# Folding a norm's scale and shift into the next matrix, a later vector setup, and two more PSUM banks for the last experts

## The chip, the cores and the metric

The kernel runs on one core of one Trainium2 chip, as one program. The metric is the device time of one execution in microseconds (us), taken as the median of several runs; lower is better.

## What is computed

The reference takes `x` and a context, both 8 x 256 x 128 (fp32), and adds four parts to `x` in turn, each behind a LayerNorm and scaled with the tanh of a gate:

```python
x = x + tanh(g_xattn[0]) * softmax_attention(layernorm(x), ctx)      # 16 heads of 8
x = x + tanh(g_ffn[0])   * local_transformer(layernorm(x))           # 2 layers
x = x + tanh(g_xattn[1]) * causal_linear_attention(layernorm(x), ctx)
x = x + tanh(g_ffn[1])   * experts(layernorm(x))                     # 32 experts of 64, top 8, one shared
```

A layer of the local transformer is window attention (8 heads of 64, window 64) and a feed-forward part, which the change touches:

```python
h = (h - mu) / jnp.sqrt(var + 1e-05) * lg + lb      # lg, lb: 128 values per layer
h = h @ w1 + b1                                     # 128 -> 2 x 341
a, g = jnp.split(h, 2, axis=-1)
h = a * jax.nn.gelu(g, approximate=False)
x = x + h @ w2 + b2
```

## The kernel before

The eight sequences are worked through in four turns (`TURNS`) of two (`NB`), here called pairs; a turn is `front`, `attention`, `local`, `linear`, and then the experts of this turn are filled in, step by step (`fill`, `step`), between the attention instructions of the next turn. Behind the last turn there is no next one, so its experts run by themselves: this is the tail. The program is written by hand, one function body for each engine (`block.tensor`, `block.vector`, `block.scalar`, `block.gpsimd`, `block.sync`), with semaphores between them; each engine works off its instructions in the order in which the text gives them. Features lie on the 128 partitions, the 512 tokens of a pair along the free axis, in two halves (`cols(b)`) of one sequence each. PSUM is eight banks of 128 x 512 fp32.

*Setup.* Small vectors (biases, scales) are loaded as rows of one tile `vrow` by DMAs that ScalarE issues, turned by TensorE (L630) and copied to the columns of `vcol` (L1520). Behind this VectorE splits a row of biases into three bf16 parts and forms `vhalf`, `bdg` and `bog` (L1526 to L1545), which completes the semaphore `s_setup`. TensorE waits for it before it turns the first inputs (L667), centres them (L643), forms their variance (L647) and projects the context (L689). VectorE splits the projected keys (L1563 to L1569) into bf16 parts and copies those into a stack (L1584). GpSimd multiplies the rotation tables (L539 to L542), clears the stack's tail (L551) and the padded values (L555).

*Feed-forward norm, 4 pairs x 2 layers x 2 sequences.* VectorE multiplies the centred values in PSUM with the inverse deviation (L1559, `normal`) and then takes them times `lg` plus `lb`, in place (L1809), which raises `s_l_affine`. TensorE waits for that and forms the hidden layer (L1044) in three chunks (`HCH`: 128, 128 and 85 columns of each half of `w_1`); ScalarE takes the gelu of one half with the bias of `vcol` (L1418), VectorE multiplies the other (L1828), and TensorE contracts with `w_2` (L1051). In layer 1, GpSimd meanwhile forms the outer products of keys and values for the linear attention, four instructions (L594), as soon as sequence 1's attention output is added.

*Experts.* `step(k)` on TensorE gives for each pair of experts a gate matmul into bank 2 (L1143), an up matmul into bank 1 (L1150) and the down matmul of the pair before, accumulated in bank 0 (L1154, the last one L1157). ScalarE takes the tanh of the gate (L1471), VectorE forms the weighted gate (L1949), its product with 1 + tanh (L1957) and the hidden product with up (L1963). Gate n waits until tanh and weighted gate n-1 have read bank 2, up n until hidden product n-1 has read bank 1:

```python
if n >= 1:
    pe.wait_ge(s_e_hidden, of(s_e_hidden, n))
...
mm(bank[1][0:m, :], w, nT[:, :], start=True, stop=True).then_inc(s_e_up, 1)
```

`kept_awake` (L683) gives matmuls whose results nobody reads.

## Time and profile before

| | us |
|---|---|
| median of 3 runs (lowest, highest) | 1260.35 (1258.11, 1261.5) |
| the profiled execution's own time | 1257.01 |
| its span in the profile | 1255.2 |
| busy: TensorE matmuls | 1063.4 (85%) |
| busy: VectorE | 758.0 (60%) |
| busy: ScalarE | 544.6 (43%) |
| busy: GpSimd | 229.9 (18%) |

In the profile PE is TensorE's matmuls, PEld its weight loads, DVE is VectorE, ACT ScalarE, POOL GpSimd, SP the engine that issues most DMAs. An fp32 matmul shows as two PE instructions. PEclk is TensorE's granted clock as a share of 2.4 GHz; its two levels are 0.5 (1.2 GHz) and 1. "L1044" is line 1044 of the kernel; where an idle time stands in brackets, its releaser follows. The rows named in the prediction stand in a section of their own.

### The profile page before, as it was taken

To read this page: it belongs to the slowest core of one execution; us is meant where nothing else is said; L and a number is where in the kernel's file an instruction comes from. 1 tells how busy PE (TensorE), PEld (TensorE's weight loads), DVE (VectorE), ACT (ScalarE), POOL (GpSimd) and SP (SyncE) were. 2 spreads that over 40 slices of the span, in tenths; PEclk is the share of its full clock that TensorE was granted. 3 is DMA by queue.
4 is the path that set the end of the run, shared out by engine and by line. 5 is a ranking of instruction groups with operands and counts; after the bars stand their busy time and mean duration, and the time that the engine had idled before them with its cause. 6 is when DMAs were issued, how large, how long until landed. Compare 5 with 4: busy or idle time off the path is not lost.

```text
span 1255.2 us, 17685 instructions
## 1 busy us (share of the span) xinstructions
PE 1063.4 (85%) x6722; PEld 614.0 (49%) x6722; DVE 758.0 (60%) x1569; ACT 544.6 (43%) x1060; POOL 229.9 (18%) x248
## 2 busy tenths in 40 slices
PE   3888888888998888888899888888889888888888
PEld 3445646544343564654343466564534346556422
DVE  3747375366855738446775655736576574663566
ACT  3464454433444355434253446442435344635221
POOL 4014031220002305022000322312100050322100
PEclk9899999999999999999999999999999999999999
DMA  8120000001121000000012000000111200000021
GB/s 239 38 36 1 1 1 1 1 1 37 61 54 32 1 2 1 1 1 24 30 53 51 26 1 1 2 1 0 36 35 52 42 1 1 1 1 1 1 94 51
DMA packets 60868, 31.72 MB, mean 25 GB/s; under 512 B 38189, under 2 KB 51184, under 8 KB 60784
## 3 DMA queue, kind: packets, MB, share of 16 engines
q1 hardware_dynamic: 59684, 30.42, 9.0%
q8 instruction: 54, 0.88, 0.3%
q10 hardware_dynamic: 972, 0.16, 0.1%
q14 instruction: 30, 0.25, 0.1%
q0 software_dynamic: 128, 0.01, 0.0%
HBM read 28.02 MB, written 2.36 MB: 24 GB/s over the span
## 4 chain that ended last, share of the span: by engine, by line
PE 63%; DVE 21%; ACT 10%; issue 4%; DMA 1%; ACTq 1%; DVEq 0%; SPq 0%
PE bank L1150 4%; PE bank L1044 4%; PE bank L971 4%; PE bank L1143 4%; PE bank L871 4%; PE bank L683 3%; PE bank L957 3%; PE bank L1154 3%; PE bank L931 3%; PE bank L789 3%; PE bank L1002 2%; DVE mx L1758 2%; PE bank L972 2%; PE bank L643 2%; PE bank L774 2%
## 5 line engine op out<-in xcount | busy, mean ns | idle before, releaser
L580 POOL TENSOR_TENSOR arena<-arena,rot 128x256 f32<-128x256 f32 x64 | 53.0, 827 | 580.2 <-ACT arena L1346 580.2
L683 PE MATMUL bank<-cf 128*128 128x512 f32 x222 | 112.2, 615 | 4.7 <-ACT lq L1277 4.7
L871 PE MATMUL bank<-w_qkv,hT 128*128 128x512 f32 x192 | 88.7, 601 | 7.8 <-DVE hT L1655 5.1
L1298 ACT ACTIVATE PT<-bank 128x512 f32<-128x512 f32 x128 | 69.5, 594 | 58.8 <-PE bank L774 58.5
L1949 DVE SCALAR_TENSOR_TENSOR arena<-bank,vcol,wb 128x512 f32<-128x512 f32 x64 | 48.1, 751 | 75.6 <-ACT arena L1471 55.0
L1471 ACT ACTIVATE arena<-bank,vhalf 128x512 f32<-128x512 f32 (+1 forms) x68 | 46.7, 687 | 101.3 <-PE bank L1143 101.3
L1629 DVE TENSOR_REDUCE mx<-bank 128x2 f32<-128x512 f32 x128 | 81.7, 683 | 10.8 <-PE bank L746 10.6
L1403 ACT ACTIVATE PT<-bank 128x320 f32<-128x320 f32 x128 | 48.9, 433 | 64.8 <-PE bank L957 64.8
L1150 PE MATMUL bank<-nT,w_u 128*128 128x512 f32 x128 | 72.2, 646 | 4.5 <-DVE arena L1963 4.5
L1758 DVE TENSOR_REDUCE mx<-bank 128x2 f32<-128x384 f32 (+1 forms) x96 | 53.2, 597 | 33.9 <-PE bank L931 33.9
L1771 DVE RECIPROCAL rsum<-bank 128x4 f32<-128x4 f32 x64 | 11.5, 180 | 99.6 <-PE bank L985 98.8
L1143 PE MATMUL bank<-nT,w_g 128*128 128x512 f32 x128 | 70.5, 633 | 0.3 <-DVE arena L1949 0.3
L1346 ACT ACTIVATE arena<-bank 128x512 f32<-128x512 f32 x64 | 37.8, 591 | 75.7 <-PE bank L871 75.6
L971 PE MATMUL bank<-PT,lv 128*65 128x192 f32 x256 | 65.4, 337 | 5.5 <-ACT PT L1403 5.5
L1044 PE MATMUL bank<-nT,w 128*128 128x256 f32 (+1 forms) x192 | 53.4, 419 | 19.2 <-DVE nT L1809 19.2
L1590 DVE TENSOR_TENSOR arena<-arena,qk_in 128x512 f32<-128x512 f32 x64 | 49.8, 819 | 22.8 <-ACT qk_in L1333 22.8
L1154 PE MATMUL bank<-arena,w_d 128*128 128x512 f32 x120 | 61.7, 596 | 0.0
L871 PEld LDWEIGHTS bank<-w_qkv,hT 128*128 128x128 f32 x192 | 34.9, 189 | 52.0 <-issue 47.5
L594 POOL TENSOR_TENSOR arena<-kv_c 128x1024 f32<-128x1024 f32 x16 | 30.9, 1963 | 152.2 <-DVE hT L1655 152.2
L582 POOL TENSOR_TENSOR arena<-arena,rot 128x256 f32<-128x256 f32 x64 | 55.5, 867 | 0.0
L683 PEld LDWEIGHTS bank<-cf 128*128 128x128 f32 x222 | 39.5, 198 | 31.4 <-issue 24.6
L1963 DVE SCALAR_TENSOR_TENSOR arena<-bank,vcol,arena 128x512 f32<-128x512 f32 (+1 forms) x68 | 51.0, 751 | 2.4
(231 smaller groups left out, 2199.9 us busy)
## 6 DMA issues: line engine op xcount, KB each, us to landing
wb<-w_dram SPq DMA_DIRECT2D x128, 128.0 KB, 2.9
w_qkv<-in_L_ffn_wqkv SPq DMA_DIRECT2D x2, 768.0 KB
x_tok<-in_x SPq DMA_DIRECT2D x4, 256.0 KB, 3.0
c_tok<-in_ctx SPq DMA_DIRECT2D x4, 256.0 KB, 3.9
order_dram<-att SPq DMA_DIRECT2D x16, 64.0 KB, 4.1
x_tok<-order_dram SPq DMA_DIRECT2D x8, 128.0 KB, 2.0
out<-o_out SPq DMA_DIRECT2D x4, 256.0 KB, 2.3
w<-in_L_ffn_w SPq DMA_DIRECT2D x2, 341.0 KB
```

What stands on the lines that cost most here:

```text
L580: nc.gpsimd.tensor_tensor(qk_s[:, m, :, 0:h2], qk[:, m, :, h2:LD], tab[:, :, 0:h2].to_broadcast([128, LH, h2]), ALU.mult)
L582: nc.gpsimd.tensor_tensor(qk_s[:, m, :, h2:LD], qk[:, m, :, 0:h2], tab[:, :, h2:LD].to_broadcast([128, LH, h2]), ALU.mult)\
L683: mm(bank[to][:, :], mean, cf[:, 0:512], start=True, stop=True)
L871: mm(bank[proj[n % 6]][:, :], hT[:, :, :].rearrange("p b n -> p (b n)")[:, 128 * t:128 * t + 128], w_qkv[:, l, INNER * part:INNER * part + ...
L971: mm(o[:, 0:192], lv[:, TPB * bb, h, :], P[:, 0:192], start=True, stop=True)
L1044: last = mm(bank[ffb[b][c]][0:w, N * half:N * half + N], w_1[:, l, at:at + w], nT[:, cols(b)], start=True, stop=True)
L1143: mm(bank[2][0:m, :], w, nT[:, :], start=True, stop=True).then_inc(s_e_gate, 1)
L1150: mm(bank[1][0:m, :], w, nT[:, :], start=True, stop=True).then_inc(s_e_up, 1)
L1154: mm(bank[0][:, :], w_d[:, n - 2, :], hm[:, (n - 1) % 2, :], start=False, stop=False).then_inc(s_e_down, 1)
L1298: A(PT[:, n % 4, :, :].rearrange("p a b -> p (a b)"), bank[5 + n % 2][:, :], ACT.Exp, scale=float(DH) ** -0.5).then_inc(s_a_exp, 1)
L1629: V.tensor_reduce(mx[:, t, 8 * e + 2 * pp:8 * e + 2 * pp + 2], bank[3 + e][:, :].rearrange("p (a k) -> p a k", a=2), AX_X, ALU.max).then_i ...
L1758: V.tensor_reduce(mx[:, TPB * bb + t, h0:min(h0 + 2 * per, H):2], bank[mring[n % 4]][:, 0:w * per].rearrange("p (h k) -> p h k", h=per), A ...
```

## The change

Three things.

1. The norm's multiply-add goes. In the first pair, TensorE multiplies `w_1` with the shifts `lb` (twelve one-column matmuls, `shifts_contracted`, in step 2 of the attention), VectorE adds the results to the biases in `vcol` (`shifts_added`, in step 6), and GpSimd scales the rows of `w_1` with `lg`, in place. The hidden layer then waits for the norm's product itself.
2. The turn of the vectors, VectorE's chain behind it and the gates' tanh come after the first pair's input turns and norm, and with them the waits for `s_setup`.
3. In the last pair's experts, gate matmuls alternate between banks 2 and 6, up matmuls between 1 and 5; the down matmul gets a wait of its own.

```diff
@@ GpSimd, pair_turn, behind the minimum of kf
+                if i == 0:
+                    pool.wait_ge(s_shifts_contracted, 1)
+                    for l in range(LAYERS):
+                        last = nc.gpsimd.tensor_scalar(w_1[:, l, :], w_1[:, l, :], vcol[:, V_LG + l:V_LG + l + 1], None, ALU.mult)
+                    last.then_inc(s_scales_folded, 1)
@@ TensorE, setup
-            pe.wait_ge(s_bias_vectors, 16 * len(bias_loads))
-            tr(bank[1][:, 0:V_ALL], vrow[:, :], ident[0:V_ALL, 0:V_ALL]).then_inc(s_setup_turned, 1)
-            pe.wait_ge(s_setup, SET)
+            def vectors_turned():
+
+                pe.wait_ge(s_bias_vectors, 16 * len(bias_loads))
+                tr(bank[1][:, 0:V_ALL], vrow[:, :], ident[0:V_ALL, 0:V_ALL]).then_inc(s_setup_turned, 1)
...
             turns[0]["var_inputs"]()
+            vectors_turned()
+            pe.wait_ge(s_setup, SET)
@@ TensorE, attention, between scores_A(8 + s) and value_A(s - 1)
+                        if s == 2 and not before:
+                            shifts_contracted()
...
+                def shifts_contracted():
+
+                    pe.wait_ge(s_local_weights, 16 * len(local_loads))
+                    pe.wait_ge(s_setup, SET)
+                    for c, (c0, w) in enumerate(HCH):
+                        for l in range(LAYERS):
+                            for half in range(2):
+                                at = half * HID + c0
+                                last = mm(bank[0][0:w, b1_column(l, half, c) - V_B1:b1_column(l, half, c) - V_B1 + 1],
+                                          w_1[:, l, at:at + w], vcol[:, V_LB + l:V_LB + l + 1], start=True, stop=True)
+                    last.then_inc(s_shifts_contracted, 1)
@@ TensorE, local
-                        pe.wait_ge(s_l_affine, of(s_l_affine, NB * l + 1))
+                        pe.wait_ge(s_scales_folded, 1)
+                        pe.wait_ge(s_normal, of(s_normal, NB * (2 + l) + 1))
                         hidden(0, 0)
...
-                        pe.wait_ge(s_l_affine, of(s_l_affine, NB * l + 2))
+                        pe.wait_ge(s_normal, of(s_normal, NB * (2 + l) + 2))
@@ TensorE, step (gates, ups = ((2, 6), (1, 5)) in the last turn, else ((2,), (1,)))
-                        if n >= 1:
-                            pe.wait_ge(s_e_tanh, of(s_e_tanh, n))
-                            pe.wait_ge(s_e_gate_weighted, of(s_e_gate_weighted, n))
+                        if n >= len(gates):
+                            pe.wait_ge(s_e_tanh, of(s_e_tanh, n + 1 - len(gates)))
+                            pe.wait_ge(s_e_gate_weighted, of(s_e_gate_weighted, n + 1 - len(gates)))
...
-                        if n >= 1:
-                            pe.wait_ge(s_e_hidden, of(s_e_hidden, n))
+                        if n >= len(ups):
+                            pe.wait_ge(s_e_hidden, of(s_e_hidden, n + 1 - len(ups)))
...
-                        mm(bank[1][0:m, :], w, nT[:, :], start=True, stop=True).then_inc(s_e_up, 1)
+                        mm(bank[ups[n % len(ups)]][0:m, :], w, nT[:, :], start=True, stop=True).then_inc(s_e_up, 1)
+                    if k % 2 and n >= 1 and len(ups) > 1:
+                        pe.wait_ge(s_e_hidden, of(s_e_hidden, n))
@@ ScalarE, behind the first norm
+            act.wait_ge(s_bias_vectors, 16 * len(bias_loads))
+            A(tg[:, :], gate[:, :], ACT.Tanh).then_inc(s_gates, 1)
+            act.wait_ge(s_setup, SET)
...
+                if i == 0:
+                    act.wait_ge(s_shifts_added, len(HCH))
                 turns[i]["local"]()
@@ VectorE
             turns[0]["inputs_streamed"]()
+            vectors_set_up()
...
+                def shifts_added():
+
+                    dve.wait_ge(s_shifts_contracted, 1)
+                    for c, (c0, w) in enumerate(HCH):
+                        v, n = b1_column(0, 0, c), 2 * LAYERS
+                        V.tensor_tensor(vcol[0:w, v:v + n], vcol[0:w, v:v + n], bank[0][0:w, v - V_B1:v - V_B1 + n],
+                                        ALU.add).then_inc(s_shifts_added, 1)
+                    dve.wait_ge(s_shifts_added, len(HCH))
...
+                        if s == 6 and not before:
+                            shifts_added()
...
                             normal(2 + l, b, 4 - 3 * b, nT)
-                            dve.wait_ge(s_normal, of(s_normal, NB * (2 + l) + b + 1))
-                            V.tensor_scalar(nT[:, cols(b)], nT[:, cols(b)], vcol[:, V_LG + l:V_LG + l + 1],
-                                            vcol[:, V_LB + l:V_LB + l + 1], ALU.mult, ALU.add).then_inc(s_l_affine, 1)
```

`vectors_set_up` holds VectorE's instructions of the setup from L1519 on, unchanged and in their order; the two waits and the tanh that ScalarE gets behind the first norm stood ahead of it.

How the instructions move, at two places. The first is TensorE at the start of the program: `w_raw` lies in `arena`, and the row of 54 columns is the turn of the vectors. Before:

```order
L627 MATMUL bank<-cf,arena 128x128 x2
L630 MATMUL bank<-cf,arena 128x54 [waits s_bias_vectors]
L667 MATMUL bank<-cf,x_tok 128x128 [waits s_loaded,s_setup]
L667 MATMUL bank<-cf,x_tok 128x128 x3
L667 MATMUL bank<-cf,c_tok 128x128 x4
L643 MATMUL bank<-xT,cf 128x256 [waits s_stream]
L643 MATMUL bank<-xT,cf 128x256 [waits s_stream,s_context_out]
L647 MATMUL bank<-arena,cf 128x256 [waits s_squared] x2
L689 MATMUL bank<-w_a,cT 128x128 x8
```

With the change:

```order
L633 MATMUL bank<-cf,arena 128x128 x2
L677 MATMUL bank<-cf,x_tok 128x128 [waits s_loaded]
L677 MATMUL bank<-cf,x_tok 128x128 x3
L677 MATMUL bank<-cf,c_tok 128x128 x4
L653 MATMUL bank<-xT,cf 128x256 [waits s_stream]
L653 MATMUL bank<-xT,cf 128x256 [waits s_stream,s_context_out]
L657 MATMUL bank<-arena,cf 128x256 [waits s_squared] x2
L639 MATMUL bank<-cf,arena 128x54 [waits s_bias_vectors]
L699 MATMUL bank<-w_a,cT 128x128 [waits s_setup]
L699 MATMUL bank<-w_a,cT 128x128 x7
```

The turn of the vectors has moved from ahead of the input turns to behind the variance, and the wait for `s_setup` from the input turns to the projection. The second place is TensorE in the tail, from the first pair of experts on. Before:

```order
L1143 MATMUL bank<-nT,w_g 128x512 [waits s_e_gate_weighted,s_e_tanh]
L1150 MATMUL bank<-nT,w_u 128x512 [waits s_e_hidden]
L1152 MATMUL bank<-arena,w_ds 128x512
L1143 MATMUL bank<-nT,w_g 128x512 [waits s_e_gate_weighted,s_e_tanh]
L1150 MATMUL bank<-nT,w_u 128x512 [waits s_e_hidden]
L1154 MATMUL bank<-arena,w_d 128x512
```

With the change:

```order
L1168 MATMUL bank<-nT,w_g 128x512 [waits s_normal]
L1175 MATMUL bank<-nT,w_u 128x512 [waits s_logits_exp]
L1179 MATMUL bank<-arena,w_ds 128x512 [waits s_e_hidden]
L1168 MATMUL bank<-nT,w_g 128x512 [waits s_e_gate_weighted,s_e_tanh]
L1175 MATMUL bank<-nT,w_u 128x512 [waits s_e_hidden]
L1181 MATMUL bank<-arena,w_d 128x512 [waits s_e_hidden]
```

The order of the matmuls is the same; the down matmul has a wait that it had not, and the counts that gate and up wait for are one lower.

## Rows read from the trace of the kernel before

**Rows 1.** Waits (engine, line waited for: us in total, times, longest us).

```profile
PE bank L1044 <- DVE nT L1809: 19.2, 16, 2.5
```

**Rows 2.** The multiply-add's line: durations ns min/median/max, first and last start.

```profile
L1809 DVE TENSOR_SCALAR nT<-nT,vcol x16: 411/414/1871, 150.6 to 1151.9; 128x256 f32<-128x256 f32 x16
```

**Rows 3.** Timeline (start us, us), fourth pair, layer 1, sequence 0.

```profile
1141.44 0.41 DVE L1809 TENSOR_SCALAR nT<-nT,vcol 128x256 f32<-128x256 f32 x1
1141.91 1.13 PE L1044 MATMUL bank<-nT,w 128*128 128x256 f32 x4 [0.61 <-DVE nT L1809]
```

**Rows 4.** Timeline, fourth pair, layer 1, sequence 1.

```profile
1147.81 7.73 POOL L594 TENSOR_TENSOR arena<-kv_c 128x1024 f32<-128x1024 f32 x4 [38.08 <-DVE hT L1655]
1151.86 1.87 DVE L1809 TENSOR_SCALAR nT<-nT,vcol 128x256 f32<-128x256 f32 x1
1153.78 4.54 PE L1044 MATMUL bank<-nT,w 128*128 128x256 f32 x12 [2.51 <-DVE nT L1809]
1154.16 1.66 DVE L1718 SCALAR_TENSOR_TENSOR xT<-fT,tg,xT 128x256 f32<-128x256 f32 x1
1159.88 1.46 PE L1051 MATMUL bank<-arena,w 128*128 128x256 f32 x6
```

**Rows 5.** Timeline, third pair, layer 1, sequence 1.

```profile
848.72 2.86 PE L1044 MATMUL bank<-nT,w 128*128 128x256 f32 x12 [2.51 <-DVE nT L1809]
853.13 1.46 PE L1051 MATMUL bank<-arena,w 128*128 128x256 f32 x6
```

**Rows 6.** Windows (busy us by engine, granted clock, DMA), hidden layer, pairs two, three.

```profile
542.60:547.30 4.70, 4.63 (x13) 3.48 (x14) 3.04 (x5) 0.99 (x3) 2.56 (x2) 0.64 0.00 0
848.60:853.30 4.70, 4.58 (x17) 3.17 (x18) 3.48 (x6) 2.62 (x4) 2.60 (x2) 1.00 0.00 0
```

**Rows 7.** The setup: context's DMA (second row: issue to landing), then the timeline.

```profile
L436 SPq DMA_DIRECT2D c_tok<-in_ctx x1: 507/507/507, 3.0 to 3.0; - x1
DMA to landing us min/median/max: 4.3/4.3/4.3
8.15 1.28 ACT L1217 ACT_TABLE_LOAD   x1 [8.15 <-issue]
11.13 0.35 PE L630 MATMUL bank<-cf,arena 54*128 54x54 f32 x1 [4.29 <-DMA qksc<-in_L_ffn_k_scale]
15.81 1.11 PE L667 MATMUL bank<-cf,x_tok 128*128 128x128 f32 x4 [4.33 <-DVE bog L1545]
19.52 1.81 POOL L555 MEMSET arena<- 128x2048 f32 x1
21.17 1.95 PE L689 MATMUL bank<-w_a,cT 128*128 128x128 f32 x16
23.71 0.43 DVE L1567 CAST arena<-arena 128x512 bf16<-128x512 f32 x1
```

**Rows 8.** Timeline: narrow matmuls' weight loads, GpSimd's multiply; clock of 56 to 58.

```profile
30.00 1.83 PEld L722 LDWEIGHTS bank<-w_a,arena 128*128 128x128 f32 x8
43.88 1.51 POOL L573 TENSOR_SCALAR arena<-kv_c 128x512 f32<-128x512 f32 x1 [22.28 <-ACT kv_c L1287]
1190.41 0.52 PEld L1129 LDWEIGHTS bank<-w_r,nT 128*128 128x128 f32 x4 [0.62 <-DVE nT L1559]
56.00:58.00 2.00, 2.00 (x32) 1.17 (x32) 1.05 (x2) 1.09 (x2) 0.00 (x0) 0.50 0.00 0
```

**Rows 9.** Timeline, the last experts.

```profile
1205.81 1.02 PE L1154 MATMUL bank<-arena,w_d 128*128 128x512 f32 x2
1206.66 1.02 PE L1143 MATMUL bank<-nT,w_g 128*128 128x512 f32 x2
1210.01 0.75 DVE L1963 SCALAR_TENSOR_TENSOR arena<-bank,vcol,arena 128x512 f32<-128x512 f32 x1
1242.51 1.02 PE L1143 MATMUL bank<-nT,w_g 128*128 128x512 f32 x2
1249.47 1.13 PE L1157 MATMUL bank<-arena,w_d 128*128 128x512 f32 x2 [0.82 <-DVE arena L1963]
```

More of the change, by code:

```diff
@@ L639, in of @@
                     return PER_TURN[s.num] * i + n
+                gates, ups = ((2, 6), (1, 5)) if i + 1 == TURNS else ((2,), (1,))
                 def centre_pe(src, b, to, ready, count):
@@ L1215, in _ @@
                 act.dma_start(dst, src).then_inc(s_bias_vectors, 16)
-            act.wait_ge(s_bias_vectors, 16 * len(bias_loads))
-            A(tg[:, :], gate[:, :], ACT.Tanh).then_inc(s_gates, 1)
-            act.wait_ge(s_setup, SET)
             def pair_turn(i):
@@ L1224, in of @@
                     return PER_TURN[s.num] * i + n
+                gates = (2, 6) if i + 1 == TURNS else (2,)
                 def log_exp():
@@ L1470, in step @@
                             act.wait_ge(s_e_hidden, of(s_e_hidden, n - 1))
-                        A(th[0:m, n % 2, :], bank[2][0:m, :], ACT.Tanh, bias=vhalf[0:m, v:v + 1], scale=0.5)\
+                        A(th[0:m, n % 2, :], bank[gates[n % len(gates)]][0:m, :], ACT.Tanh, bias=vhalf[0:m, v:v + 1], scale=0.5)\
                             .then_inc(s_e_tanh, 1)
@@ L1518, in _ @@
             V.tensor_copy(flat(w_a), bank[0][:, 0:384])
-            dve.wait_ge(s_setup_turned, 2)
-            V.tensor_copy(vcol[:, :], bank[1][:, 0:V_ALL]).then_inc(s_setup, 1)
-            dve.wait_ge(s_constants, 16)
-            dve.wait_ge(s_bias_rows, 4 * 16)
-            r_h, r_m = (part(768 + 256 * n, 256).bitcast(BF16)[0:3, 0:ROW] for n in range(2))
-            r_f = part(1280, ROW)[0:3, :]
-            V.tensor_copy(r_h, row[:, :]).then_inc(s_row_parts, 1)
-            dve.wait_ge(s_row_parts, 1)
@@ L1528, in _ @@
-            V.tensor_tensor(r_f, row[:, :], r_h, ALU.subtract).then_inc(s_row_parts, 1)
-            dve.wait_ge(s_row_parts, 2)
-            V.tensor_copy(r_m, r_f).then_inc(s_row_parts, 1)
-            dve.wait_ge(s_row_parts, 3)
-            V.tensor_tensor(r_f, r_f, r_m, ALU.subtract)
-            V.tensor_scalar(row_p[:, :], r_h, ident[0:3, 0:1], None, ALU.mult).then_inc(s_row_parts, 1)
-            dve.wait_ge(s_row_parts, 4)
-            V.scalar_tensor_tensor(out=row_p[:, :], in0=r_m, scalar=ident[0:3, 1:2], in1=row_p[:, :],
-                                   op0=ALU.mult, op1=ALU.add).then_inc(s_row_parts, 1)
@@ L1554, in of @@
                     return PER_TURN[s.num] * i + n
+                gates, ups = ((2, 6), (1, 5)) if i + 1 == TURNS else ((2,), (1,))
                 def normal(stage, b, frm, dst):
@@ L1948, in step @@
                             dve.wait_ge(s_w_spread[p % WB], of(s_w_spread[p % WB], 32 * (p // WB + 1)))
[L1949 removed]
+                            V.scalar_tensor_tensor(out=gw[:, n % 2, :], in0=bank[gates[n % len(gates)]][:, :], scalar=vcol[:, v:v + 1],
                                                    in1=wb[:, p % WB, :], op0=ALU.add, op1=ALU.mult).then_inc(s_e_gate_weighted, 1)
                         else:
[L1952 removed]
+                            V.tensor_scalar(gw[0:m, n % 2, :], bank[gates[n % len(gates)]][0:m, :], vcol[0:m, v:v + 1], 0.5,
                                             ALU.add, ALU.mult).then_inc(s_e_gate_weighted, 1)
```

47 lines of the change are left out of this document (32 added, 15 removed).

## The prediction

> **What bounds the kernel now.** I read the view of waits first, then the timeline of the places it points to, then the windows for TensorE's granted clock. TensorE is the engine whose work follows end to end; the chain that ended last is mostly its own. So only time in which TensorE stands still, or runs at the lower clock, can be won. The waits give one line for the multiply-add that the change removes: TensorE stood 19.2 us in 16 waits on it, at most 2.5 us each [rows 1]. Its own durations show two kinds: 0.41 us at the median, 1.87 us at most [rows 2]. Start times put the four long ones at layer 1, sequence 1 of each pair of sequences, while GpSimd forms the outer products; the twelve others take 0.41 us.
>
> **1. The scale and shift leave the loop (16 places).** *Twelve short ones.* The multiply-add starts at 1141.44 and the first matmul of the hidden layer at 1141.91 [rows 3]. The product before it ends as the multiply-add can start, at about 1141.41. If TensorE waits for that product alone, with the same 0.06 us hand-over, it starts at 1141.47: 0.44 us earlier. The table load ahead of this chunk's activation ends before that activation is due even then, so nothing else takes the place of the wait. 12 x 0.44 = 5.3 us.
>
> *Four long ones.* GpSimd's four outer products run from 1147.81 for 7.73 us, 1.93 us each; the multiply-add issued at 1151.86 ends at 1153.73, 0.1 us after the third of them, and the hidden layer starts at 1153.78 [rows 4]. The product before it (one operand in PSUM) is not held up and ends at about 1151.82. New start 1151.88: 1.90 us earlier, 4 x 1.90 = 7.6 us. What is late next is the residual update of the stream (1154.16, 1.66 us, held up in the same way) [rows 4]. It moves forward, is freed by the same third outer product at about 1153.6, and ends near 1154.0; TensorE asks for the first gated product behind it only after three chunks and the first running sum, some 4 us behind the start. So it hides. The Trainium skill, page "SBUF — State Buffer", section "SBUF: two separate sides", says that the port pair of VectorE and GpSimd is an exclusive lock held for the whole instruction; by that rule too the wait goes with the instruction, and the rows agree.
>
> *The clock behind the long stall.* From the start of that hidden layer to the contraction, TensorE takes 6.10 us in the last pair (1153.78 to 1159.88) [rows 4], and 4.41 us in the third (848.72 to 853.13) [rows 5]. The granted clock explains it: 0.64 of 4.7 us in one such stretch, 1.00 in the third pair's [rows 6]; pairs one and four look like pair two. TensorE had stood idle 2.5 us before. That leaves some 0.6 us of idle time, as much as at the short places, where the first four passes take 1.13 us [rows 3], the pace of the third pair's twelve in 2.86 [rows 5] and not of the last pair's twelve in 4.54 [rows 4]: there the clock kept its 2.4 GHz level. I expect the same here: 3 x 1.69 = 5.1 us. Bounds: 0 to 5.1. I take the upper one, since the short places are nearest. Sum of part 1: **-18.0 us**.
>
> **2. Vectors set up behind the first norm.** Now TensorE turns the vectors at 11.13, and the first input turns wait until 15.81, because the vector chain on VectorE has to end: 4.68 us [rows 7]. The context has landed at 3.0 + 4.3 = 7.3 us [rows 7], and ScalarE's first table load ends at 9.4, just where the copy of the context needs it. From the first turn to the first projection it takes 15.81 to 21.17 = 5.36 us [rows 7]. So the norm's matmuls would end at 7.35 + 5.36 = 12.7; then vectors and chain, 4.68 us: projection at 17.4 instead of 21.17, 3.75 us won. The gate's tanh, behind one more table load, ends near 15.5, before it is used. But one thing collides: the split of the keys runs its SBUF-to-SBUF cast 2.54 us behind the projection's start (23.71 against 21.17), now at 19.95, into GpSimd's long memset from 19.52 to 21.33 [rows 7], which does not move, since the rotation tables ahead of it wait for DMAs. If it is held up as the multiply-add of rows 4 was, 1.35 us are lost. Bounds for the part: 2.4 if held up, 3.75 if a memset holds nothing up; less if the memset itself is pushed back and the first stack turns wait for it, 1.0. I take 2.4, the row of the same kind of instruction (one operand in SBUF). The same section of the skill would hold up the cast only if it runs in a mode that takes both ports; that is my 2.4, otherwise 3.75. **-2.4 us**.
>
> **3. The fold itself (first pair only).** *TensorE:* twelve one-column matmuls, each two passes with a 128-wide weight load, so 24 loads. Nothing in the trace is this narrow. The nearest are the 32-column logits, four loads in 0.52 us, 0.13 each, at full clock, and the 128-column queries at the lower clock, eight loads in 1.83, 0.23 each [rows 8]. The place has the lower clock (0.50 from 56 to 58) [rows 8], which before the change lasted another 1.4 us: 6 loads at 0.23 and 18 at 0.13 make 3.7 us; bounds 3.1 and 5.5. VectorE and ScalarE wait for scores there, so nothing covers it. The skill's page "TensorE: Matmul & The Clock Gate", section "LDWEIGHTS (loading the stationary operand)", gives columns / 1.2 ns, or 107 ns a load at either clock: an estimate of 2.6 us by that page. *VectorE:* three small additions and two hand-overs, by my estimate 0.55 us in all, between reductions that fill it there; 0 if they hide, 0.55 if not, I take 0.4 us. *GpSimd:* it scales two matrices of 682 columns; its 512-column multiply took 1.51 us [rows 8], so 2.0 each, in a stretch where it otherwise waits for layer 0. Hidden, except that the small SBUF casts of the third row maximum fall into it and can be held up until one ends: 0 to 2 us, I take 0.6. **+4.7 us** (3.5 to 8). The wait of layer 0 on the scaled matrix is met long before.
>
> **4. Two gate and two up banks in the last experts.** TensorE's six passes of a pair of experts need 3 x 0.85 = 2.56 us (1205.81 to 1206.66 is one matmul) [rows 9], but a pair takes 2.99 us: gates at 1206.66 and 1242.51, twelve pairs apart [rows 9]. The rest is TensorE waiting for the one up bank. With two, gate and up wait for work a pair older; the new wait is that of the down matmul on its own pair's hidden product. That chain is 1206.66 to 1210.76, 4.10 us plus 0.06 [rows 9]; five matmuls in order put the down matmul 4.27 us behind its gate. It fits by 0.1 us, too little to load its weights ahead, so I add 0.04: 2.60 us. Fifteen pairs x 0.39 = 5.9 us; the last down matmul (1249.47) [rows 9] stays 4.16 us behind its gate either way. Bounds: 6.5 with no loss, 2.0 if every down matmul loses 0.3 us to its weight load. VectorE's three instructions of up to 0.75 us a pair stay below that. **-5.9 us**.
>
> **Sum:** -18.0 - 2.4 + 4.7 - 5.9 = -21.6 us. Against the profiled execution's own 1257.0 (span 1255.2) that is 1235.4; it ran 3.3 us below the median of the runs shown, 1260.35, against which it is 1238.7. I forecast **1238.5 us**.
>
> **Rivals.**
> *The clock falls all the same* (20%). For it: pair three kept its clock after the same stall, so the fall hangs on more than the length of one stall, and shorter idle stretches stay around the place. A fall there would eat the 5.1 us. Against it: the short places do not show it. Time 1243.8.
> *The tail stays in lockstep* (15%). If the down matmul's new wait ends last and its weights are loaded bare each time, a pair takes 2.86 us and the part gives 2.0: 1242.6. Against it: the 0.1 us of slack; for it: how thin it is.
> *The change doesn't do what it says* (3%): the hidden layer waits for something else as late as the multiply-add. Nothing in rows 3 or 4 ends there, and the turned heads come later in the order. Together with dear fold costs: 1250.
> *Slower* (2%). One mechanism: in the tail TensorE now waits within a pair just before the down matmul; should those waits bring the clock to its 1.2 GHz level and keep it there, a pair costs 6 x 0.85 = 5.12 us, 15 x 2.13 = 32 us more than now; with the other parts (-15.7) 1277. It decides if the chain from gate to hidden product grows past 4.27 us. Against it: the tail now idles 0.4 us in every pair and its matmuls still run at 0.85 us [rows 9].
>
> **How the numbers follow.** The forecast's case has 60%: 1234 to 1243, from the bounds of the setup (1.4), the fold (-1.2 to +3.3) and the tail. The range takes in the clock rival and the lockstep rival with dear folds, up to 1247, and goes down to 1232, as a measurement may lie near the profiled run's level: 1232 to 1247. About 0.3%, 4 us, is what a measurement of this kernel can tell from no change. Even with no clock won, the tail at 2.0, the setup at 1.0 and the fold at 8.0, 7.9 us remain. Faster by over 0.3%: 0.96; within: 0.02; slower: 0.02.
>
> **What would show it.** Part 1: no wait of TensorE over 0.7 us before the hidden layer, 6.10 shrinking to about 4.4 us in pairs one, two and four, with granted clock 1.00 there. Part 2: the first projection near 17.4, and the cast of the split ending at about 21.7 (held up) or 20.4. Part 3: 24 loads in 3 to 5.5 us before the third step's values, a small cast of the row maximum stretched beyond 0.5 us. Part 4: gates 2.6 us apart in the tail and about 6 us less from the first expert gate to the last down matmul. I would be wrong if the four long stalls stayed, if the clock fell elsewhere in each pair, or if the fold held the first pair up for more than 8 us.

## The result, and the profile after

The changed kernel takes 1243.45 us (median of 4 runs, 1241.64 to 1247.16), the kernel before 1260.92 us (median of 4, the three shown ahead and one more). The ratio is 0.9876, 95% interval 0.9846 to 0.9906, so 11.8 to 19.4 us less. The forecast was 1238.5 with a range of 1232 to 1247: the time lies in it, some 5 us on the slow side. The profiled execution is the slowest of the four, 1247.16 us (span 1245.4), while the profiled one of before, 1257.01, lies below all of its runs shown. So the spans of the two profiles differ by 9.8 us and the medians by 17.5.

Start times in the two traces tell where the 9.8 us come from. The marker is the query projection of the linear part, L1089 before and L1114 after, whose first matmul starts once per pair.

| place | before | after | gained |
|---|---|---|---|
| pair 1: start to the marker | 253.99 | 254.35 | -0.36 |
| marker 1 to marker 2 | 304.30 | 301.66 | 2.64 |
| marker 2 to marker 3 | 304.35 | 302.61 | 1.74 |
| marker 3 to marker 4 | 306.76 | 301.61 | 5.15 |
| marker 4 (1169.40, 1160.23) to the end | 85.8 | 85.2 | 0.6 |

Part 1 first. The waits of TensorE for the hidden layer, after (columns: us in total, times, longest):

```profile
PE bank L1068 <- DVE nT L1596: 6.9, 16, 0.6
```

Before, these were 19.2 us in 16 waits, up to 2.5 us each [rows 1]. TensorE now waits for the norm's product, and nothing took the place of the old wait. The last pair's long place, in its timeline (start, duration, engine, line, then idle time before and what ended it):

```profile
1145.82 0.42 DVE L1596 TENSOR_TENSOR nT<-bank,ln_r 128x256 f32<-128x256 f32 x1 [2.76 <-ACT ln_r L1271]
...
1146.30 2.86 PE L1068 MATMUL bank<-nT,w 128*128 128x256 f32 x12 [0.61 <-DVE nT L1596]
1146.68 1.61 DVE L1766 SCALAR_TENSOR_TENSOR xT<-fT,tg,xT 128x256 f32<-128x256 f32 x1
```

The twelve passes take 2.86 us, as in the third pair before [rows 5], instead of 4.54 [rows 4], and the contraction starts at 1150.71, 4.41 us behind their start instead of 6.10. The residual update (1146.68, 1.61 us) is still held up beside the outer products, and nobody waits for it. Now the windows of the changed kernel (stretch, its length, busy time of five engines, then TensorE's granted clock as a share of full speed, DMA share, GB/s):

```profile
240.40:244.80 4.40, 4.37 (x16) 3.00 (x17) 3.33 (x5) 3.23 (x5) 4.40 (x3) 1.00 0.00 0
268.00:276.00 8.00, 6.59 (x18) 4.43 (x19) 3.89 (x8) 1.36 (x3) 2.01 (x3) 0.57 0.00 0
572.00:576.00 4.00, 3.09 (x12) 2.62 (x13) 1.48 (x5) 0.38 (x1) 2.02 (x3) 0.59 0.00 0
872.00:880.00 8.00, 6.38 (x18) 4.23 (x18) 4.16 (x8) 1.09 (x3) 2.01 (x3) 0.57 0.01 2
1176.00:1200.00 24.00, 20.69 (x40) 9.02 (x40) 9.52 (x30) 6.98 (x14) 1.56 (x1) 0.59 0.19 58
```

and the same view of the kernel before, at the answering places:

```profile
238.90:243.30 4.40, 4.40 (x13) 3.11 (x12) 2.38 (x3) 1.29 (x3) 1.95 (x2) 0.61 0.00 0
268.00:276.00 8.00, 5.68 (x26) 3.91 (x26) 3.63 (x9) 2.62 (x7) 2.02 (x3) 1.00 0.00 0
876.00:884.00 8.00, 6.34 (x18) 3.99 (x18) 4.18 (x8) 1.15 (x3) 2.01 (x3) 0.60 0.00 1
1184.00:1206.00 22.00, 16.38 (x44) 6.66 (x45) 11.29 (x32) 7.34 (x14) 1.63 (x1) 0.92 0.16 52
```

In the hidden layer the clock is at its 2.4 GHz level, as forecast. But some 25 to 30 us on, between the heads of the linear part or just behind them, it is at 1.2 GHz in every pair, and again at the start of the tail. Before, pairs one and two kept it there. Its pair three did not (876 to 884), and that is the pair whose hidden layer had kept its clock [rows 5, 6]. That row was there to be read. These are the heads in the changed kernel, pair one:

```profile
266.28 0.33 PE L1133 MATMUL bank<-cf,att 128*128 128x128 f32 x1 [0.21 <-DVE att L1922]
267.08 0.70 PE L1136 MATMUL bank<-nvT,w_c 128*128 128x256 f32 x2 [0.47 <-ACT nvT L1477]
268.93 0.47 PE L1133 MATMUL bank<-cf,att 128*128 128x128 f32 x1 [1.15 <-DVE att L1922]
269.20 1.92 PE L693 MATMUL bank<-cf 128*128 128x512 f32 x2
```

L693 is a filler (`kept_awake`), 1.02 us at full clock and 1.92 here. TensorE idles 1.15 us ahead of the third head (L1133). In the kernel before, the same head stands behind the same 1.15 us, and the filler behind it runs at full clock:

```profile
268.56 0.33 PE L1108 MATMUL bank<-cf,att 128*128 128x128 f32 x1 [1.15 <-DVE att L1877]
268.73 1.02 PE L683 MATMUL bank<-cf 128*128 128x512 f32 x2
```

So the idle time at this place is not by itself what brings the lower clock here.

Part 4, the tail, third and fourth pairs of experts and the last:

```profile
1201.87 1.02 PE L1168 MATMUL bank<-nT,w_g 128*128 128x512 f32 x2
1204.45 1.02 PE L1168 MATMUL bank<-nT,w_g 128*128 128x512 f32 x2
1235.35 1.02 PE L1168 MATMUL bank<-nT,w_g 128*128 128x512 f32 x2
1239.50 1.12 PE L1184 MATMUL bank<-arena,w_d 128*128 128x512 f32 x2 [1.42 <-DVE arena L2008]
```

From 1201.87 to 1235.35 there are thirteen pairs at 2.575 us; before it was 2.99 [rows 9]. The last down matmul is 4.15 us behind its gate. The pace of part 4 is all there, and the clock at the tail's start (0.59 for 24 us, 0.92 before) took most of it back in this execution: from the gate of the first pair of experts to the last down matmul it takes 47.55 us (1191.95 to 1239.50) against 51.10 before (1198.37 to 1249.47), 3.55 less where the forecast had about 6. Parts 2 and 3 are the first pair's, and their rows come with the experiments that have them alone.

### The profile page after: what moved, and what is told of

Its sections match the earlier page's. It is cut to its first block, busy times and chain, and to the rows that moved or that the text cites. A ratio compares the mean times of both kernels' runs of the same rounds, so it can differ in the third digit from the quotient of the medians.

```text
span 1245.4 us, 17730 instructions
## 1 busy us (share of the span) xinstructions
PE 1073.4 (86%) x6746; PEld 625.9 (50%) x6746; DVE 746.9 (60%) x1556; ACT 543.8 (44%) x1059; POOL 234.8 (19%) x250
## 4 chain that ended last, share of the span: by engine, by line
PE 66%; DVE 20%; ACT 10%; issue 4%; DMA 1%; SPq 0%; DVEq 0%; ACTq 0%
PE bank L1168 5%; PE bank L1175 5%; PE bank L995 4%; PE bank L883 4%; PE bank L1068 4%; PE bank L1181 4%; PE bank L693 3%; PE bank L981 3%; PE bank L955 3%; PE bank L1026 2%; DVE mx L1806 2%; PE bank L799 2%; PE bank L996 2%; PE bank L653 2%; PE bank L970 2%
## 5 line engine op out<-in xcount | busy, mean ns | idle before, releaser
L693 PE MATMUL bank<-cf 128*128 128x512 f32 x222 | 112.4, 616 | 5.0 <-ACT lq L1305 5.0
L693 PEld LDWEIGHTS bank<-cf 128*128 128x128 f32 x222 | 39.5, 199 | 31.1 <-issue 23.8
L1068 PE MATMUL bank<-nT,w 128*128 128x256 f32 (+1 forms) x192 | 48.1, 387 | 6.9 <-DVE nT L1596 6.9
```

Of the source, the lines that this page charges most:

```text
L693: mm(bank[to][:, :], mean, cf[:, 0:512], start=True, stop=True)
L1068: last = mm(bank[ffb[b][c]][0:w, N * half:N * half + N], w_1[:, l, at:at + w], nT[:, cols(b)], start=True, stop=True)
```

## Experiments

The three parts were run apart and the whole once more, on one chip; the next four kernels ran on a second chip and the last four on a third. Each ratio is against the kernel before on the same chip, so kernels of different chips are compared by their ratios.

**Two banks alone.** The kernel before, with the diff's hunks on `gates` and `ups` only:

```diff
+                gates, ups = ((2, 6), (1, 5)) if i + 1 == TURNS else ((2,), (1,))
...
+                    if k % 2 and n >= 1 and len(ups) > 1:
+                        pe.wait_ge(s_e_hidden, of(s_e_hidden, n))
```

> The kernel before with part 4 alone: two gate and two up banks in the last experts. If the forecast's term is right whatever the rest does: 5.2 to 5.9 us less than before, expert gates 2.58 to 2.60 us apart in the tail from the third pair of experts on, where the changed kernel's profile had 2.575 (1201.87 to 1235.35, thirteen pairs) and the kernel before 2.97. Rival (the gain hangs on the clock at the tail's start, which was 0.50 to 0.55 in the changed kernel from 1190 to 1200): without the fold the clock there is 0.8 or more as before, and the part still gives 5; if a clock fall at the tail's start comes with the two banks themselves, under 3 us are left.

1253.53 us against 1260.99, ratio 0.9945 (0.9926 to 0.9965): 6.9 us less. Gates start 2.575 us apart. Two of the rows (L1145 is the gate here), ten pairs apart:

```profile
1213.76 1.02 PE L1145 MATMUL bank<-nT,w_g 128*128 128x512 f32 x2
1239.51 1.02 PE L1145 MATMUL bank<-nT,w_g 128*128 128x512 f32 x2
```

Part 4 is worth what was forecast or a little more. In its one profile the stretch from the last marker on takes 82.66 us against 85.77, only 3.1 less.

**The vectors' setup alone.** The hunks on `vectors_turned`, `vectors_set_up` and ScalarE's gate tanh only:

```diff
             turns[0]["var_inputs"]()
+            vectors_turned()
+            pe.wait_ge(s_setup, SET)
```

> The kernel before with part 2 alone: the vectors set up behind the first norm. If the forecast's term holds: 2.4 us less. Rival (TensorE idles some 4 us ahead of the projections, so that its clock is down through the first projections and again in the query projection, as in the changed kernel, where 2.3 us of lead at the first keys shrank to 0.4 at the first row maximum): 0 to 0.5 us less, first projection near 17.7, granted clock 0.50 from there to 30.

1259.24 us, ratio 0.9992 (0.9969 to 1.0016): no difference that can be told, and the interval holds the forecast's 2.4 us as well as the rival's 0 to 0.5. Yet the trace has the gain: the first marker is at 250.83 instead of 253.99, 3.16 us earlier. Its first projection:

```profile
17.36 3.78 PE L691 MATMUL bank<-w_a,cT 128*128 128x128 f32 x16 [4.69 <-DVE bog L1551]
```

It starts at 17.36, forecast 17.4, and takes 3.78 us instead of 1.95 [rows 7]. Granted clock there:

```profile
12.00:17.30 5.30, 0.68 (x3) 0.21 (x2) 4.37 (x11) 2.80 (x6) 5.30 (x16) 0.73 0.97 337
17.30:21.00 3.70, 3.63 (x16) 3.49 (x16) 1.39 (x3) 0.00 (x0) 3.58 (x8) 0.50 1.05 346
```

TensorE stood idle for 4.69 us and met its work at the 1.2 GHz level. Before, an idle time of 4.33 us stood ahead of the first input turns, and these ran at the lower clock too: four in 1.11 us [rows 7], where four of the same shape take 0.60 at full clock (at 270.76 in the run with one more filler, below). The edit moved the wait from ahead of the turns to ahead of the projection, and the projection now has the lower clock behind it. The mean clock of this kernel's twelve executions is 0.965 to 0.978, that of the 25 of before beside it 0.974 to 0.981. In this profile the later parts gave back what the start won: marker 3 to marker 4 takes 307.06 us (306.76 before), marker 4 to the end 88.4 (85.8 before).

**The fold alone.** The change without parts 2 and 4.

> The kernel before with parts 1 and 3 alone: the scale and shift folded, vectors and banks as before. Forecast: -18.0 + 4.7 = 13.3 us less. Rival (the clock fall that the long stall brought is not gone but comes some 25 us later, between the linear part's heads, and at the start of the tail): the hidden layers gain 4.4 us in pairs one, two and four, some 1 to 2 us of it are lost again in each pair behind them, and 8 to 11 us are left.

1252.01 us, ratio 0.9946 (0.9925 to 0.9968): 6.8 us less by the ratio, 9.0 by the medians. That is well below the forecast's 13.3; the rival's 8 to 11 holds the one figure and not the other. The first pair shows the fold's price (PE, POOL and DVE rows of its timeline):

```profile
57.06 4.72 PE L905 MATMUL bank<-vcol,w 128*128 128x1 f32 x24
61.88 3.98 POOL L578 TENSOR_SCALAR w<-w,vcol 128x682 f32<-128x682 f32 x2 [16.29 <-PE bank L905]
65.11 0.78 DVE L1587 CAST mx_p<-mx 128x16 bf16<-128x16 f32 x1
66.13 0.17 DVE L1591 CAST mx_p<-mx_r 128x16 bf16<-128x16 f32 x1
```

The 24 shift passes take 4.72 us, 0.197 each. The small cast runs into GpSimd's scaling and takes 0.78 us instead of 0.17, so 0.6 as forecast. Clock from 52 to 66, here and (second row) in the kernel without the fold, further down:

```profile
52.00:66.00 14.00, 13.50 (x133) 9.25 (x135) 7.03 (x15) 5.45 (x12) 3.98 (x2) 0.52 0.01 2
```
```profile
52.00:66.00 14.00, 13.15 (x202) 7.07 (x200) 11.27 (x25) 9.45 (x20) 0.00 (x0) 0.77 0.02 5
```

So the clock stays low with the fold in place: without it, it is back up at some 59 us.

**The whole again.**

> The whole change once more, on the chip of the three parts alone. If the parts are independent, its gain is the sum of theirs to within 1.5 us, near 17.5; its profile is a second execution to compare places of the clock's fall with: if the fall near 269 us is a property of the kernel it is there again, if it is chance it is elsewhere or gone.

1244.91 us, ratio 0.9871 (0.9848 to 0.9895), 16.3 us less. The fall between the heads is there again in pair one (the filler takes 1.91 us) and in the others at some 571, 875 and 1175. The three parts by their ratios sum to 14.7 us; that is 1.6 short of the whole, about the 1.5 asked for, and the intervals are wider than that. The expectation's 17.5 is 1.2 too much.

**Part 1 without the fold.** The multiply-add is left out and nothing is folded, so scale and shift of the feed-forward norm are not computed.

```diff
-                            V.tensor_scalar(nT[:, cols(b)], nT[:, cols(b)], vcol[:, V_LG + l:V_LG + l + 1],
-                                            vcol[:, V_LB + l:V_LB + l + 1], ALU.mult, ALU.add).then_inc(s_l_affine, 1)
```

> The kernel before with part 1 alone: the multiply-add is gone and nothing is folded, so the scale and shift of the feed-forward norm are left out of the computation. Forecast: 18.0 us less than before. Rival (the clock fall moves to the linear part's heads, some 25 us behind, as in the runs so far): the hidden layers gain the 18 us, 1.8 + 1.0 + 1.5 us go again in pairs one, two and four, and up to 3 us at the tail's start: 10 to 14 us less. Beside the fold kernel of the first runs (6.8 us less by the ratio, 9.0 by the medians) the difference is the fold's own price, 4.7 by the forecast.

1247.15 us against 1259.83, ratio 0.9885 (0.9856 to 0.9915): 14.5 us less, 12.7 by the medians, so nearer to the rival's 10 to 14 than to the forecast's 18.0, which lies just inside the interval (10.7 to 18.1). Its profile is one of the slower of its six executions (1249.75; three took 1242.5 to 1244.9). First marker at 249.11, 4.88 us earlier, and the forecast's three terms for one pair are 3 x 0.44 + 1.90 + 1.69 = 4.91. In the later pairs the gain shrinks: marker to marker takes 301.08, 302.57 and 307.10 us, that is 3.2, 1.8 and -0.3 less than before, and marker 4 to the end 88.1, 2.3 more. The windows show the lower clock behind it (hidden layer of pair one, heads of pair one, then two of pair three):

```profile
236.00:244.00 8.00, 7.33 (x28) 4.67 (x27) 3.50 (x6) 3.47 (x6) 3.71 (x3) 1.00 0.00 0
266.00:272.00 6.00, 5.66 (x22) 4.77 (x22) 1.24 (x3) 1.87 (x5) 1.56 (x3) 0.72 0.00 0
866.00:872.00 6.00, 4.37 (x16) 2.42 (x16) 3.84 (x7) 0.38 (x1) 2.02 (x3) 0.72 0.00 0
876.00:886.00 10.00, 9.87 (x35) 6.82 (x36) 6.47 (x27) 4.78 (x11) 1.57 (x1) 0.66 0.01 2
```

Against the fold alone, 6.8 us less by its ratio, the fold costs 7.7 us, a difference of two figures that are each known to some 3 to 4 us; by the first markers of two profiles (255.72 against 249.11) it is 6.6.

**One more filler at the heads, three at the tail's start.**

```diff
-                            if t % TPB:
+                            if t:
                                 kept_awake(1, 7)
...
+            last["kept_awake"](1, 3)
             last["weights_turned"]()
+            last["kept_awake"](2, 3)
             last["bias_started"]()
```

> The whole change, with three more groups of filler matmuls in idle time of TensorE: one between the heads of the linear part (a 1.15 us gap) in every pair, one ahead of the last turn of the expert weights and two behind it. If the lost time is the clock fall between these heads and at the tail's start: granted clock 1.00 near 269, 573, 875 and 1176, and 4 to 7 us less than the whole change. Rival (the fall just moves on once more, or the fillers delay what comes behind them): within 1.5 us of the whole change, with low clock elsewhere in each pair.

1249.16 us, ratio 0.9907 (0.9876 to 0.9938), against 0.9871 for the whole change: not faster. By the ratios it is 4.5 us slower, but the intervals overlap, and its executions fall in two groups: three take 1244.5 to 1245.7 us, as the whole change does, and three 1252.6 to 1253.6. The profile is one of the slower three. In it the clock does hold between the heads, and then it is low behind them:

```profile
264.00:272.00 8.00, 5.89 (x23) 2.97 (x22) 6.33 (x13) 0.93 (x3) 2.02 (x3) 1.00 0.00 0
278.00:282.00 4.00, 4.00 (x19) 3.53 (x19) 3.28 (x20) 2.05 (x5) 0.00 (x0) 0.57 0.00 0
302.00:310.00 8.00, 8.00 (x23) 3.02 (x23) 2.19 (x4) 1.28 (x2) 1.49 (x1) 0.57 0.01 2
312.00:324.00 12.00, 10.62 (x32) 4.62 (x31) 7.92 (x15) 1.56 (x3) 0.00 (x0) 0.72 0.13 36
```

From marker 1 to marker 2 it takes 307.42 us, where the whole change had 301.66 and 303.28. At the tail's start the fillers may have paid: marker 4 to the end is 79.9 us, against 85.2 and 82.5 in the two profiles of the whole change; but the next two kernels, without them, have 80.9 and 80.7. My expectation of 4 to 7 us is refuted.

**Fillers ahead of the first projections.**

```diff
             vectors_turned()
+            turns[0]["kept_awake"](4, 7)
             pe.wait_ge(s_setup, SET)
```

> The whole change, with four filler matmuls in TensorE's idle 4.5 us ahead of the first projections. If the clock at the start is what took the setup's gain: first projections at 1.00, 1.95 us instead of 3.78, and 1.5 to 2.3 us less than the whole change. Rival (VectorE's chain sets the first row maxima, or the clock falls at 26 or 50 all the same): under 0.7 us.

1244.01 us, ratio 0.9869 (0.9845 to 0.9894): the same as the whole change, as its rival had it. The step itself worked. Its projection, GpSimd's long memset and the cast of the split:

```profile
17.53 2.05 PE L699 MATMUL bank<-w_a,cT 128*128 128x128 f32 x16 [1.04 <-DVE bog L1581]
19.16 1.80 POOL L556 MEMSET arena<- 128x2048 f32 x1
20.24 1.00 DVE L1605 CAST arena<-arena 128x512 bf16<-128x512 f32 x1
```

The projection is back to 2.05 us. Now the cast does meet the memset and takes 1.00 us instead of 0.43 [rows 7], 0.57 lost. In the changed kernel, whose projection was slow, it started at 21.37, behind the memset (19.37 to 21.18), and took 0.43. The Trainium skill, page "SBUF — State Buffer", section "SBUF: two separate sides", has GpSimd lock the port pair that it shares with VectorE, and so block a VectorE instruction that needs it too; the 1.00 us agrees in kind, as the cast ends at 21.24, 0.28 us behind the memset.

**The shift passes at another place.** They stand in the first pair's local attention where four fillers stood; the additions are behind the norm there, and GpSimd's scaling is behind its rotations of layer 0.

```diff
                                 var_pe(1, 1, 1)
-                                kept_awake(4, 0)
+                                if before:
+                                    kept_awake(4, 0)
+                                else:
+                                    shifts_contracted()
```

> The whole change, with the 24 shift passes in the first pair's local attention where four filler matmuls stood, the three additions behind the norm there, and GpSimd's scaling behind its rotations of layer 0. If the fold costs what the trace shows (24 passes in 4.72 us at 0.50 clock on the path, the clock kept low behind them, a held-up cast of 0.6): 4 to 6 us less than the whole change, almost nothing left of the fold's price. Rival (the passes only shift a wait that VectorE's reductions or the row-maximum DMAs would set anyway): under 2 us less.

1242.62 us, ratio 0.9855 (0.9833 to 0.9876): by the ratios 2.0 us less than the whole change, which is the rival's figure, and within the uncertainty. The passes, now mostly at full clock:

```profile
93.05 2.72 PE L907 MATMUL bank<-vcol,w 128*128 128x1 f32 x24
97.13 0.29 DVE L1713 TENSOR_TENSOR vcol<-vcol,bank 128x4 f32<-128x4 f32 x3
97.15 5.18 PE L881 MATMUL bank<-w_qkv,hT 128*128 128x512 f32 x6 [1.38 <-DVE hT L1695]
```

The clock falls during the last of them (1.00 from 93 to 95, 0.53 from 95 to 96) and stays low. They end 1.4 us before the next work is ready, and the six projection passes behind them take 5.18 us instead of 2.74. The local part's first projection starts at 83.09 (87.23 in the whole change), the first hidden layer only at 151.82 (154.36): 4.1 us won, 1.6 of them lost again.

**The long stall put back.**

```diff
                         pe.wait_ge(s_normal, of(s_normal, NB * (2 + l) + 2))
+                        if l + 1 == LAYERS:
+                            pe.wait_ge(s_stream, of(s_stream, 2 * NB + 1))
```

> The whole change, with the long stall put back: at layer 1, sequence 1 the hidden layer also waits for the stream's update on VectorE (1146.68 for 1.61 us in the changed kernel), four places of 2.05 us. If the clock's fall only changes its place (the stall brings it into the hidden layer and the linear part's heads then keep their clock): per pair of sequences 2.05 + 1.7 in the hidden layer, less 2 at the heads, so 1.3 to 2.5 us each, 5 to 10 us more than the whole change, and granted clock 1.00 near 269 to 277 in the pairs where the hidden layer has it low. Rival (each idle stretch brings its own fall): 3.75 us in pairs one, two and four and 2.05 in pair three, 13 us more, low clock at both places.

1255.87 us, ratio 0.9966 (0.9942 to 0.9991), by the ratios 12 us more than the whole change: near the rival's 13. Windows (hidden layer and heads of pair one, hidden layer and heads of pair two):

```profile
241.00:246.00 5.00, 4.32 (x13) 3.50 (x14) 1.38 (x3) 0.95 (x3) 3.08 (x3) 0.66 0.00 0
272.00:280.00 8.00, 7.53 (x23) 5.04 (x22) 2.60 (x5) 1.75 (x4) 2.01 (x3) 0.58 0.01 2
543.00:549.00 6.00, 3.26 (x16) 2.51 (x15) 2.81 (x4) 3.07 (x6) 6.00 (x4) 1.00 0.00 0
574.00:584.00 10.00, 8.38 (x27) 5.60 (x26) 4.41 (x8) 1.75 (x4) 2.01 (x3) 0.66 0.00 0
```

In pair one the clock is low at both places, so a fall in the hidden layer does not guard the heads. In pair two the stall itself brought none. Pair three has it low at both again (0.72 from 850 to 856 and from 882 to 888), pair four at neither (1.00 from 1150 to 1160 and from 1182 to 1190), only behind the heads (0.57 from 1193 to 1197). My theory that the fall only changes its place is refuted as a rule, and so is the rival's rule of low clock at both places in every pair.

**No filler between the heads.** `kept_awake(1, 7)`, two filler matmuls per pair, is taken out there.

> The whole change, without the two filler matmuls between the heads of the linear part, which TensorE runs in each pair. The fillers stand in idle time. If low clock is a matter of how idle TensorE is around there: the fall comes earlier and lasts longer, 0.5 to 2 us more per pair, 2 to 8 us more in all. Rival (the sum of low clock in a pair depends little on this one place, as the filler added in the run before gained nothing): within 1.5 us of the whole change.

1246.29 us against 1258.44, ratio 0.9914 (0.9885 to 0.9942), 5.4 us more than the whole change by the ratios and 1.4 by the medians; inconclusive. Marker to marker it takes 301.80, 302.82 and 301.56 us, as with the fillers. Behind the last marker its profile has the lower clock for longer (0.57 from 1172 to 1200, against 0.65 and 0.70 in the two of the whole change), at 85.3 us to the end, against 85.2 and 82.5:

```profile
1172.00:1200.00 28.00, 22.82 (x43) 9.77 (x44) 12.77 (x35) 7.44 (x14) 1.56 (x1) 0.57 0.17 49
```

**Two up banks, one gate bank.** The kernel before with `gates, ups = ((2,), (1, 5))` in the last turn.

> The kernel before with two up banks in the last experts and still one gate bank. If the up bank is what TensorE waited for, as the forecast says: 2.57 to 2.60 us per pair of experts, as with both. Rival (with the up bank doubled the gate's bank waits last: it is free when the weighted gate is formed, 1.6 us behind its matmul and later as VectorE then runs the hidden product of the pair before first): 2.7 to 2.9 us per pair, 1 to 4 us less than before instead of 7.

1256.25 us, ratio 0.9985 (0.9959 to 1.001). Its profile is the slowest of its twelve executions, 1268.39 us, but the clock is full between these two gates, thirteen pairs apart:

```profile
1220.16 1.10 PE L1145 MATMUL bank<-nT,w_g 128*128 128x512 f32 x2
1256.66 1.10 PE L1145 MATMUL bank<-nT,w_g 128*128 128x512 f32 x2
```

A pair takes 2.808 us, the rival's figure: with the up bank doubled, TensorE waits for the gate's bank. Both are needed for 2.575.

**Both mended places together.** Shift passes in the local attention behind one filler, four fillers ahead of the first projections.

> The whole change, with the shift passes in the local attention behind one filler matmul, GpSimd's scaling behind its rotations of layer 0, and four fillers ahead of the first projections. If the two parts add up: 1.6 and 0.9 us (what each had alone by the ratios, against the whole change), with the clock kept at 94 to 102 another 1 to 2: 1240 to 1241.5 us, the lowest so far. Rival (clock falls further on in the first pair take it back, as they did with the shift passes alone): 1242 to 1244.

1240.18 us against 1258.44, ratio 0.986 (0.9827 to 0.9892). Its median is the lowest of all and inside the 1240 to 1241.5 expected. But the kernel before is faster on this chip too: by the ratios it is 17.6 us less than before, against 16.3 for the change as it stands, and the intervals overlap. Its profile is the slowest of the five, 1248.96 us. The shift passes, here at full clock from end to end:

```profile
93.81 2.45 PE L907 MATMUL bank<-vcol,w 128*128 128x1 f32 x24
```

That is 0.102 us each. The filler ahead of them left a gap of 0.79 us behind them instead of 1.38, and the clock fell there all the same, later: the projection passes behind took 4.54 us. This profile also answers the run with one more filler. It has no such filler, and from marker 1 to marker 2 it takes 306.69 us (307.42 there), with lower clock behind the heads as well:

```profile
274.00:282.00 8.00, 8.00 (x32) 6.06 (x31) 4.92 (x22) 3.77 (x9) 1.42 (x1) 0.57 0.00 0
290.00:320.00 30.00, 26.59 (x118) 12.93 (x117) 19.21 (x47) 8.80 (x12) 1.49 (x1) 0.83 0.10 37
```

So it is not shown that the filler brought the low clock behind the heads there.

## Why the forecast came out 5 us low

**Part 1, forecast -18.0, measured -14.5 (-18.1 to -10.7).** The first two terms are right: no long wait is left, and at full clock the hidden layer starts and runs as worked out. The third term, the clock (5.1 us), was right in its place and wrong in the sum. The forecast looked only at the stretch behind the stall. The runs show the clock at its lower level somewhere else in each pair, mostly between the linear part's heads, some 25 to 30 us behind. The first pair of the kernel without fold gained 4.88 of 4.91 us, its later ones 3.2, 1.8 and -0.3 of 4.9, 3.2 and 4.9. By the times alone the shortfall of this part is within the uncertainty; with the fold in place it is not (13.3 forecast for the two, 6.8 measured, 4.0 to 9.5). The forecast's closing sentence named this as a sign of being wrong, that "the clock fell elsewhere in each pair", and it came. But no rival priced it; the 20% rival, with the same 1243.8 us, had the fall stay in the hidden layer, and that is not what happened.

The comparison at one clock does not settle how much the term lost. Without its clock term the forecast is 12.9 us. The two fastest executions of the kernel without fold, 1242.51 and 1243.64 us at a mean clock of 0.983 and 0.982, lie 12.4 to 14.2 us below four of before at 0.983 (1256.07 to 1256.69). But the one at 0.979 (1244.89) lies 16.3 to 17.1 below four of before at 0.979 on its chip (1261.18 to 1261.99), and the one at 0.974 (1250.94) 16.0 below the one there at 0.974 (1266.92). What does speak against the term as a sum is the mean clock itself: 0.973 to 0.983 in these six executions, 0.974 to 0.983 in the eleven of before beside them. Had three low stretches gone and none come, it would be higher.

**Part 2, forecast -2.4, measured -1.0 (-3.9 to +2.0) in the whole time, -3.2 at the first marker.** The start of the projection was right (17.4, 17.36). Two steps were wrong, with opposite signs: the projection takes 3.78 us instead of 1.95, since it runs at the lower clock behind TensorE's idle 4.7 us (with fillers there it takes 2.05); and so the split's cast comes too late to meet the memset. That the two errors are of like size is luck. The forecast priced a collision that the lost clock prevented. With the clock kept the collision is there, at 0.57 us and not 1.35.

**Part 3, forecast +4.7, measured 6.6 to 7.7.** The size of the 24 loads was off: 6 at 0.23 and 18 at 0.13 us make 3.7, and the trace has 24 at 0.197, 4.72 us. The forecast had the clock come back 1.4 us into them, as it did without them; it stayed at 0.50 through all of them and beyond. A pass was priced too high at either clock (0.197 and, in the last run, 0.102 us), and with the clock as forecast the measured rates would make 3.0 us: the miss is the clock's. The cast held up for 0.6 and the cheap additions (0.28 us for three) are as forecast. Part of what remains is lower clock behind: 0.57 from 100 to 104 us, where the kernel without fold has 1.00. The Trainium skill, page "TensorE: Matmul & The Clock Gate", section "LDWEIGHTS (loading the stationary operand)", gives columns / 1.2 ns. For 128 columns that is an estimate of 107 ns; 2.45 us for 24 passes at full clock, 0.102 each, agrees, and 0.197 at the lower clock does not. There the measurement decides.

**Part 4, forecast -5.9, measured -6.9 (-9.3 to -4.4).** The pace was right, 2.575 us against 2.60, and the last down matmul is as far behind its gate as worked out. The reason given was half of it: "TensorE waiting for the one up bank" is the first wait, the one gate bank the second, 2.81 us a pair. In the profile of the changed kernel the part hardly shows, because TensorE's clock was low for most of 24 us at the tail's start. The rival with the clock lost in the tail's steady run did not come: its matmuls stay 0.86 us apart.

**Sum.** By single runs: -14.5 - 1.0 + 7.7 - 6.9 = -14.7 us; the whole gave -16.3 and, in the first measurement, -15.6 by its ratio. Against -21.6, part 1's 3.5 us, put down to its clock term, and the fold's 3.0 make 6.5 us; part 4 gave 1.0 more than forecast and part 2 1.4 less. Each single figure has an interval of several us, so the split is rough. The time lies in the range because the range was wide enough for a lost clock term, not because the terms were right.

**What stays open.** Why the clock is low at one place and not at the other. In all nine profiles without the long stall it fell at the heads of pair one or within some 10 us behind them. With the stall, the profiles of before, of the two banks alone and of the setup alone kept it there, those with the stall put back and with two up banks did not, though this last one runs the same instructions as before up to the tail. So it also changes from one execution to another, and one profile for each kernel is thin ground for the pattern. The idle times at the heads of pair one are the same in before, with full clock, and in the change, with low clock, so the place alone does not tell. What the change did to the mean is plain: 59 executions of before have a mean clock of 0.974 to 0.984, the eight of the change 0.968 to 0.975.

## What to carry to other kernels

Here the clock of a stretch could not be told from the stretch itself. A term like "the stall goes, so the clock stays" should be priced with the next place where it can fall, and a trace in which one pair of four behaves otherwise shows such a place. Setup work that is put on the path once is paid at the clock of that place; moving it to where fillers stood gained 2.0 us here, within the uncertainty. When a buffer is doubled to remove a wait, ask which wait comes last next; here both banks had to be doubled for the pace of 2.575 us.

## What the hardware showed that I had not expected

- More fillers did not make the kernel faster. One of 0.86 us in the gap of 1.15 us had the clock at its upper level between the heads and at its lower level 10 to 50 us later in the one profile; another kernel without it has the same there, so that the filler is the cause is not shown.
- The same idle times, up to 1.15 us between the heads, stand at full clock in one profile and at the lower clock in another.
- A one-column pass with its weight load costs 0.102 us at full clock and 0.197 at the lower one: its time goes with the clock.
- The time of this kernel goes with its mean granted clock. Of the 59 executions of before, those at 0.983 take 1256.1 to 1256.7 us and those at 0.974 take 1266.9 to 1267.5, over 10 us for 0.009. Two profiles of two kernels should be compared pair by pair before their spans are.
